# Cross-attention and mixture of experts on one core: values projected ahead of the queries, input rows loaded in three later pieces

**Profile.** The page is one execution under the profiler, slowest core; times in us unless marked ns, Lnnn a source line. Parts: engine busy times, 40 slices in busy tenths (PEclk is TensorE's granted clock), DMA queues, the critical chain, the costliest instruction groups (busy, mean ns, idle before and its releaser), DMA issues.

```text
span 405.5 us, 8258 instructions
## 1 busy us (share of the span) xinstructions
PE 363.1 (90%) x3046; PEld 312.4 (77%) x3046; DVE 293.6 (72%) x660; ACT 189.5 (47%) x264; POOL 212.9 (53%) x309
## 2 busy tenths in 40 slices
PE   3787899999999999994429999999999999999994
PEld 3665587878787877672418898989898999989893
DVE  6686877878787777858843787776778777776851
ACT  4433557575757565576116244363634335263320
POOL 8669867676768472444364028082543618160434
PEclk9999999999999999998658999999999999999999
DMA  7885815352514256135137029092553809140224
GB/s 217 227 206 170 215 37 140 97 148 92 156 55 132 81 134 195 58 101 171 27 105 286 2 39 275 14 270 56 185 136 114 213 15 282 31 53 9 27 30 49
DMA packets 38333, 49.16 MB, mean 121 GB/s; under 512 B 7155, under 2 KB 34197, under 8 KB 37269
## 3 DMA queue, kind: packets, MB, share of 16 engines
q1 hardware_dynamic: 29652, 34.93, 29.0%
q0 software_dynamic: 6144, 8.33, 11.0%
q10 hardware_dynamic: 2496, 5.38, 4.2%
HBM read 27.60 MB, written 8.41 MB: 89 GB/s over the span
## 4 chain that ended last, share of the span: by engine, by line
PE 76%; DVE 8%; DMA 5%; POOL 3%; issue 3%; ACT 3%; SPq 1%; ACTq 0%; POOLq 0%; DVEq 0%
PE ps L2011 22%; PE ps L2023 19%; PE ps L1427 5%; PE ps L1277 4%; PE ps L1294 4%; DVE nm L899 3%; PE ps L2034 3%; PE ps L1313 3%; PE ps L1280 2%; PE ps L1438 2%; PE ps L1478 2%; PE ps L1339 2%; DMA w_hi<-nmT 2%; PE ps L1994 2%; PE ps L1297 2%
## 5 line engine op out<-in xcount | busy, mean ns | idle before, releaser
L1851 POOL DMA_INDIRECT out_dram<-Y,scatter_idx x32 | 51.3, 1603 | 105.4 <-DVE Y L1975 90.0
L1893 ACT ACTIVATE hr<-ps,b_sb 128x512 f32<-128x512 f32 x64 | 43.2, 686 | 99.1 <-PE ps L2011 63.2
L899 DVE TENSOR_REDUCE nm<-ps 128x2 f32<-128x512 f32 (+1 forms) x96 | 62.6, 683 | 14.5 <-PE ps L1280 13.6
L2023 PE MATMUL ps<-w_hi,h_hi 128*128 128x256 f32 x224 | 63.3, 282 | 0.0
L2023 PE MATMUL ps<-w_lo,h_hi 128*128 128x256 f32 x224 | 62.6, 279 | 0.0
L2023 PE MATMUL ps<-w_hi,h_lo 128*128 128x256 f32 x224 | 62.5, 279 | 0.0
L1950 DVE CAST h_hi<-hr 128x512 fp32r<-128x512 f32 x60 | 27.3, 454 | 39.5 <-ACT hr L1893 39.5
L2011 PE MATMUL ps<-XT_hi,w_hi 128*128 128x512 f32 x128 | 51.3, 401 | 1.0 <-DVE XT_lo L1981 1.0
L2011 PE MATMUL ps<-XT_lo,w_hi 128*128 128x512 f32 x128 | 51.1, 399 | 0.0
L2011 PE MATMUL ps<-XT_hi,w_lo 128*128 128x512 f32 x128 | 51.0, 399 | 0.0
L2023 PEld LDWEIGHTS ps<-w_hi,h_lo 128*128 128x128 f32 x224 | 42.1, 188 | 1.5
(11 more groups left out here) (272 smaller groups left out, 892.5 us busy)
## 6 DMA issues: line engine op xcount, KB each, us to landing
raw<-in_L_ffn_w_dram SPq DMA_DIRECT2D x12, 1024.0 KB, 8.2
raw<-in_L_ffn_w_dram ACTq DMA_DIRECT2D x4, 1024.0 KB, 5.6
c_sb<-in_ctx_dram SPq DMA_DIRECT2D x8, 256.0 KB, 3.8
out_dram<-x_all SPq DMA_DIRECT2D x8, 256.0 KB, 3.2
xn_rows<-x2n SPq DMA_DIRECT2D x7, 256.0 KB, 3.8
x_all<-in_x_dram SPq DMA_DIRECT2D x1, 1280.0 KB, 6.8
w_lo<-k_h SPq DMA_DIRECT2D x9, 128.0 KB, 2.8
w_hi<-q_h SPq DMA_DIRECT2D x9, 128.0 KB, 2.5
```

The costliest lines, as they stand in the source:

```text
L899: dve.tensor_reduce(nm[:, tile, h:h + count], max_bank[u % 2].rearrange("p (h j) -> p h j", h=count), AX_X, ALU.max, negate=True).then_inc ...
L1851: pool.indirect_dma_start(out_rows[:, :], bass.IndirectOffsetOnAxis(ap=scatter_idx[:, ST * e + j:ST * e + j + 1], axis=0), Y[q][:, j, :], ...
L1893: act.activation(hr[c % 2][:, :], h_bank[c % 4], ACT.Relu, bias=b1_sb[q][:, c:c + 1]).then_inc(hr_ready, 1)
L2023: last = pe.matmul(y_bank[j // 2][:, (j % 2) * D:(j % 2 + 1) * D], a[c % 4][:, j * P:(j + 1) * P], w[q][:, c, :], start=(c == 0 and n == 0 ...
```

**Starting point.**

| | us |
|---|---|
| median of 3 runs | 407.81 (407.62 to 410.68) |
| profiled execution, its own time | 407.31 |
| its span | 405.5 |
| TensorE (PE) busy | 363.1, 90% |
| VectorE (DVE) busy | 293.6, 72% |
| GpSimd (POOL) busy | 212.9, 53% |
| ScalarE (ACT) busy | 189.5, 47% |

**Reference program.**

```python
def _L0_xattn_ref(q, k, v, W_q, W_k, W_v, b_v, W_o, b_o):   # q: layernorm(x), k = v: ctx, 8 x 256 x 256
    qh = (q @ W_q).reshape(B, S, 16, 16); kh = (k @ W_k).reshape(B, S, 16, 16)
    vh = (v @ W_v + b_v).reshape(B, S, 16, 16)
    scores = jnp.einsum('bihd,bjhd->bhij', qh, kh) * scale
    scores = jnp.where((j < i) | (i == 0) & (j == 0), scores, -jnp.inf)
    probs = jax.nn.softmax(scores, axis=-1)
    return jnp.einsum('bhij,bjhd->bihd', probs, vh).reshape(B, S, 256) @ W_o + b_o

x = x + _L0_xattn_ref(_layernorm(x), ctx, ctx, W_q, W_k, W_v, b_v, W_o, b_o)
x = x + moe(_layernorm(x), wg, w1, b1, w2, b2)   # 8 experts, top 2, capacity 512, hidden size 1024
```

**Change tried.** Batch 1's values are projected ahead of its queries, and the load of batches 3 to 7 of x becomes three: batch 3 where the whole load was, batch 4 at the start of step 0 behind a wait for the first maxima's landing, batches 5 to 7 behind step 0's stacks, followed by the two small copies into the spare row. The statistics of each batch wait for their own piece.

```diff
             def step(s):
                 to = (s + 2) % BUFS
+                if s == 0:
+                    sp.wait_ge(max_stacked, 16)
+                    sp.dma_start(x_all[:, 8:10, :], x_tiles[:, 8:10, :]).then_inc(x4_loaded, 16)
                 if s + 4 < B:
                     sp.wait_ge(cT_lo_ready, s + 3)
                     load_context(s + 4)
...
                     for row in (stack_queries, stack_keys) if s == 0 else (stack_keys, stack_queries):
                         row(s, to)
+                if s == 0:
+                    sp.dma_start(x_all[:, 10:, :], x_tiles[:, 10:, :]).then_inc(x5_loaded, 16)
+                    sp.dma_start(xn_rows[0:1, 0:D], bo.rearrange("(a n) -> a n", a=1)).then_inc(spare_row, 16)
+                    sp.dma_start(xn_rows[0:1, D:D + TOPK], bo[0:TOPK].rearrange("(a n) -> a n", a=1)).then_inc(spare_row, 16)
...
             step(-2)
             step(-1)
-            sp.dma_start(x_all[:, 6:, :], x_tiles[:, 6:, :]).then_inc(x_loaded, 16)
-            sp.dma_start(xn_rows[0:1, 0:D], bo.rearrange("(a n) -> a n", a=1)).then_inc(spare_row, 16)
-            sp.dma_start(xn_rows[0:1, D:D + TOPK], bo[0:TOPK].rearrange("(a n) -> a n", a=1)).then_inc(spare_row, 16)
+            sp.dma_start(x_all[:, 6:8, :], x_tiles[:, 6:8, :]).then_inc(x_loaded, 16)
             steps(step)
...
                 if s == 0:
                     dve.wait_ge(x_loaded, 16)
+                if s == 1:
+                    dve.wait_ge(x4_loaded, 16)
+                if s == 2:
+                    dve.wait_ge(x5_loaded, 16)
...
             keys(-1)
+            project_values(0)
             queries(-1)
             a_scores(-1, 0)
-            project_values(0)
             a_scores(-1, 1)
```

More of the change, by code:

```diff
@@ L154, in attention @@
     x0_loaded, x1_loaded, x2_loaded, x_loaded = sem("x0_loaded"), sem("x1_loaded"), sem("x2_loaded"), sem("x_loaded")
+    x4_loaded, x5_loaded = sem("x4_loaded"), sem("x5_loaded")
     ctx_loaded = [sem(f"ctx_loaded{q}") for q in range(2)]
```

**Outcome.** New time over old: 1.0078, so slower.

The changed kernel takes 413.03 us (median of 20 runs, 408.3 to 414.81) against 408.84 us before (20 runs, 407.53 to 412.55): ratio 1.0078, 95% interval 1.0058 to 1.0098. The forecast was 407.0 us, so it missed in direction too. The two traces therefore lie further apart than the medians.

What follows compares the result with a forecast made beforehand. Up to about 52 us a chain alternating between TensorE, VectorE, the first maxima's transfer and GpSimd was taken as the bound. About 0.95 us gained, less 0.15 for the 768 KB piece: 407.8 - 0.8 = 407.0 us, range 405.8 to 408.4.

Steps and rivals of the forecast that it cites:

- their collision: Near 47 us, the 768 KB piece is sent while expert weights still load; 0.15 us taken as its cost.
- the way to the other side: Past 53 us, the 768 KB delay the second maxima; scores of 53.49 slip 1 to 1.5 us, ending about 408.5 us.
- the sum: Whole kernel: 407.8 us less 0.8 us gives 407.0 us.
- said to cost nothing: Between keys and queries, the projection fills TensorE's 2.67 us wait; batch 1's later queries feed a stack issued only at 23 us.
- VectorE's 0.33 us of idle time: After the subtraction done at about 22.91, VectorE waits for scores; moving the projection gains 0.3 us there, not 1.42.
- The gain: Up to GpSimd's first mask: 0.66 us plus 0.3 us by which GpSimd's work starts earlier, about 0.95 us.
- GpSimd as its limit: GpSimd works unbroken until 37.93 and its first mask starts at 38.59, capping that part of the saving at 0.66 us.
- a transfer of the first maxima: Took 3.61 us, partly under x's 1,280 KB load; with 256 KB ahead, 2.2 to 2.8 us, saving 0.8 to 1.4.

**Why the prediction was wrong.**

**The main cause is the place of the 768 KB piece, the rows of x for batches 5 to 7.** Before the scores of batch 1 can become probabilities, a small transfer of 16 KB has to bring that batch's row maxima (the second maxima) into its stacked queries. The changed kernel sends the piece just ahead of this transfer. The forecast took 0.15 us for their collision, and put a slip of 1 to 1.5 us only into the way to the other side. That term is the step that failed: sent there, the piece costs 3.0 to 3.7 us. Sent behind the maxima's landing instead, it brought the changed kernel from a ratio of 1.0078 to 0.9994, a kernel with the three pieces but without the moved projection from 1.0040 to 0.9967, and the changed kernel with GpSimd held back (below) from 1.0034 to 0.9943: 0.84, 0.73 and 0.91% of some 409 us, and in none of the three pairs do the intervals touch. With the piece ahead, the small transfer took 5.2 to 6.5 us (6.06 in the changed kernel) and TensorE waited 1.5 to 2.2 us for it; with the piece behind, it took at most 3.2 to 3.9 us and TensorE did not wait for it. The mechanism stood in the forecast, as its way to the other side; its size was too small there, and the sum took 0.15 us for it.

The small transfer goes out on ScalarE's queue and the piece on the sync queue. The Trainium skill says in "DMA: Bandwidth & Descriptors", section "Issuing engines are not separate DMA queues", that transfers issued by different engines end up on the same 16 DMA engines and interleave. The traces agree: although it has a queue of its own, in three pairs of runs the small transfer took at least 1.3, 1.7 and 1.9 times as long beside the piece.

The wait in the traces, 1.5 to 2.2 us, is less than the 3.0 to 3.7 us of the paired runs. In one execution TensorE also ran 2.5 us at a granted clock of 0.50 behind the wait; the three other traces with the piece ahead show 1.00 there. So where the rest goes stays open.

**The moved projection was said to cost nothing, because it fills an idle stretch of TensorE, and the queries behind it feed transfers that are sent later anyway.** VectorE's 0.33 us of idle time did go. What the step missed is an order between two other engines. VectorE splits the first maxima, those of batch 0, into two bf16 parts with two small operations. Before, it did so about 0.3 us ahead of GpSimd's subtraction of the context, a 128x512 operation. That subtraction starts 6.24 us behind the statistics of the next rows of x in both traces, as GpSimd's chain starts from them. The split started 5.92 us behind them before and 6.51 us after, because TensorE, which makes the last scores that the split needs, ran at a mean clock of 0.57 from 23 to 27 us, and the statistics, at 25.69 us, now lie inside this stretch. In a second execution of the kernel before, of 410.06 us, the clock fell from 22 to 25 us, ahead of the statistics at 28.03, and the split still came 5.92 us behind them; in the changed kernel with both costs taken away, whose clock was 1.00 from 20 to 28 us, it came 5.93 us behind them. Over all ten traces, the four with the low clock right behind the statistics have 6.51 to 6.66 us there, the six others 5.92 or 5.93. So the move put the order at risk, and the low clock turned it.

GpSimd then runs first, and the two operations take 1.03 and 1.20 us in place of 0.20 and 0.19. TensorE stood still from 31.2 to 34.5 us, until the split was done; its clock then fell to a mean of 0.57 for 33 to 41 us, and the next queries took 2.57 us, where twelve matmuls of this shape take 1.42 at the full clock. With GpSimd made to wait for the split, the ratio went from 1.0078 to 1.0034, and from 0.9994 to 0.9943 where the piece was sent late: 1.8 and 2.1 us. The intervals of each pair overlap at their ends (1.0058 against 1.0067, 0.9959 against 0.9970), so the size is not firm, but the two agree, and the two operations are back at 0.2 us. The Trainium skill says in "GPSIMD Engine Reference", section "1. Specifications", that GpSimd shares its SBUF interfaces with VectorE and contends with VectorE instructions in a 2-port mode or with two SBUF inputs. The trace agrees: the second operation reads two SBUF tiles and took 1.20 us beside GpSimd's addition, 0.19 us without it.

**The gain was there and was under-sized.** The forecast was about 0.95 us, with GpSimd as its limit, and a transfer of the first maxima of 2.2 to 2.8 us; that transfer landed within 2.45 us. With both costs taken away the change is faster by 0.57% (0.30 to 0.84), or 2.3 us (1.5 us by the medians); the pieces alone, the last one late, by 0.33% (0.05 to 0.62). How the gain is shared between the pieces and the projection is not shown. GpSimd's limit was read from an execution of 407.31 us, below all 20 times of that kernel. The second one, of 410.06 us, had its first mask at 41.48 us and not at 38.59, and the kernel with both costs away had it at 38.83. The sum also started from 407.8 us, the median of three runs; twenty gave 408.84, which is 1.0 us of the distance between 407.0 and 413.03.

**What stays open.** Twelve matmuls without use in the projection's old place brought the changed kernel to 1.0006 although they add work and leave the piece where it was. In the profiled execution they put the split ahead of GpSimd again, which by the runs above is worth 0.44 to 0.51%; the other 0.2 to 0.3% is within the intervals. That execution was the slowest of its 12, so whether the filler also keeps the clock up in others is not known. The moved projection alone (ratio 1.0014) was not told from no change.

**What to carry to other kernels.**

When a large load is cut up and its pieces are sent later, list what will be in flight where each piece lands. If a small transfer that an engine waits for is among it, let the piece wait for that transfer's landing, as the change did for the first maxima and not for the second. Where work moves within an engine's program, also look for operations of VectorE and GpSimd that passed each other by a few tenths of a microsecond; a semaphore wait there made the order certain. One profile is one execution: see where its own time lies among the runs before a limit is read from it.

**What the runs showed that was not expected.**

- A VectorE operation on 32 columns took 1.20 us beside a GpSimd operation on 512 columns and 0.19 us otherwise, and it ended within 0.1 us of that operation's end. The same was seen with the projection moved alone (1.04 and 1.20 us).
- The clock differs between executions of one kernel: one trace of the kernel before shows 1.00 for 20 to 28 us, another a mean of 0.53 for 22 to 25 us.
- A transfer of 16 KB took at most 2.45 us with little else in flight, and 6.54 us beside a load of 768 KB sent ahead of it on another queue.
